# Dummy matmuls, an own semaphore, moved bias work and moved loads at the head of a one-core graph attention and MoE kernel

## The edit

TensorE runs 40 matmuls of 128 columns of ones into a bank that the fold overwrites, as soon as VectorE has set `ones_half`, now its first instruction. The first piece of Wq counts on its own semaphore, so that ScalarE splits it without waiting for the first piece of Wk. The bias columns are scaled, split and widened by GpSimd instead of VectorE, after the same six loads. GpSimd runs one `pow` on constants at its start. ScalarE issues the first rows of x and the first values between the two halves of the weight split, on its own queue; SyncE no longer issues them. ScalarE and VectorE read the first four folds, then split the first values, then read the last four folds. The gate weights are split after the bias rows.

```diff
-                        sp.dma_start(dst[:, o, :], src[o * P:(o + 1) * P, :]).then_inc(loaded[o], 16)
+                        sp.dma_start(dst[:, o, :], src[o * P:(o + 1) * P, :]
+                                     ).then_inc(wq0_loaded if src is Wq and o == 0 else loaded[o], 16)
...
-            load_group(0)
+            sp.dma_start(key_in, keyT_v[:, :, 0:GW]).then_inc(key_loaded, 16)
...
+            nc.gpsimd.memset(rstd[:, :], 1.0).then_inc(ident_step, 1)
+            pool.wait_ge(ident_step, 3)
+            nc.gpsimd.tensor_tensor(rstd[:, :], rstd[:, :], neg_half[:, :], ALU.pow)
...
+            pool.wait_ge(b_loaded, 16 * 6)
+            nc.gpsimd.tensor_scalar(bm_row, bm_row, WS * WS, None, ALU.mult)
+            splits = ((bk_col, bk_split), (bv_col, bv_split), (bq_col, bq_split))
+            for col, _ in splits:
+                last = nc.gpsimd.tensor_scalar(col[:, :], col[:, :], WS, None, ALU.mult)
+            last.then_inc(b_scaled, 1)
+            pool.wait_ge(b_scaled, 1)
+            for col, split in splits:
+                last = nc.gpsimd.tensor_copy(split[:, :, 0], col[:, :])
+            last.then_inc(b_hi, 1)
+            pool.wait_ge(b_hi, 1)
+            for col, split in splits:
+                last = nc.gpsimd.tensor_tensor(split[:, :, 1], col[:, :], split[:, :, 0], ALU.subtract)
+            last.then_inc(b_hi, 1)
+            pool.wait_ge(b_hi, 2)
+            for wide, split in ((bk_wide, bk_split), (bv_wide, bv_split)):
+                for h in range(2):
+                    last = nc.gpsimd.tensor_copy(wide[:, h, :, :], split[:, :, h:h + 1].to_broadcast([P, KC, P]))
+            last.then_inc(bias_cols_wide, 1)
...
-            def split_weights(pairs, loaded):
+            def split_weights(pairs, loaded, alone=None):
                 for o in range(KC):
-                    act.wait_ge(loaded[o], 32)
-                    for dst, src in pairs:
+                    for i, (dst, src) in enumerate(pairs):
+                        if alone and o == 0:
+                            act.wait_ge(loaded[o] if i else alone, 16)
+                        elif i == 0:
+                            act.wait_ge(loaded[o], 32)
                         nc.scalar.activation(dst[:, 0, o, :], src[:, o, :], ACT.Copy, scale=WS).then_inc(w_hi, 1)
 
-            split_weights(((wq, wq_raw), (wk, wk_raw)), wqk_loaded)
+            split_weights(((wq, wq_raw), (wk, wk_raw)), wqk_loaded, wq0_loaded)
+            nc.scalar.dma_start(x_in, x_groups[:, 0:GT, :]).then_inc(x_loaded, 16)
+            nc.scalar.dma_start(val_in, valueT_v[:, :, 0:GW]).then_inc(val_loaded, 16)
             split_weights(((wv, wv_raw), (wmT, wmT_raw)), wvm_loaded)
...
-            for i in range(2 * KC):
-                act.wait_ge(fold_mm, i + 1)
...
+            for i in range(KC):
+                fold_high(i)
...
             split_values(0)
+            for i in range(KC, 2 * KC):
+                fold_high(i)
...
+            nc.vector.memset(ones_half[:, :], 1.0).then_inc(ones_ready, 1)
             nc.vector.memset(ones[:, :], 1.0).then_inc(ones_ready, 1)
...
-            for wide, col in ((bk_wide, bk_col), (bv_wide, bv_col)):
-                for k in range(KC):
-                    nc.vector.tensor_scalar(wide[:, 0, k, :], ones[:, :], col[:, k:k + 1], None, ALU.mult)
...
-                    nc.vector.scalar_tensor_tensor(wide[:, 1, k, :], ones[:, :], col[:, k:k + 1], wide[:, 0, k, :],
-                                                   ALU.mult, ALU.subtract)
...
+            for i in range(KC):
+                fold_low(i)
             spread(0)
             split_values(0)
+            for i in range(KC, 2 * KC):
+                fold_low(i)
             mean_shift(0)
             for s in range(GT):
                 low_rows(0, s)
             bias_rows()
+            split_gate_weights()
...
+            pe.wait_ge(ones_ready, 1)
+            for _ in range(WARM):
+                nc.tensor.matmul(ps[:, 2 * KC - 1, 0:P], ones_half[:, :], ones_half[:, :], start=True, stop=True)
             fold(0, wq, wk)
```

More of the change, by code:

```diff
@@ L57, in graph_attention_moe_kernel @@
     LEAD, PAIRS = 33, 6
+    WARM = 40
     AT_ONCE = 3
@@ L197, in graph_attention_moe_kernel @@
         bq_split = sb("bq_split", [P, KC, 2], F16)
+        bk_split = sb("bk_split", [P, KC, 2], F16)
+        bv_split = sb("bv_split", [P, KC, 2], F16)
         bg_all = sb("bg_all", [P, E], F32)
@@ L296, in graph_attention_moe_kernel @@
         wqk_loaded, wvm_loaded, be_loaded = w_be_loaded[:KC], w_be_loaded[KC:], w_be_loaded
-        BE_LOADED = 32 + 16
+        BE_LOADED = [16 + 16] + [32 + 16] * (2 * KC - 1)
         w_hi = sem("w_hi")
@@ L336, in graph_attention_moe_kernel @@
         q_stored = sem("q_stored")
-        q_loaded = sem("q_loaded")
+        wq0_q_loaded = sem("wq0_q_loaded")
+        wq0_loaded, q_loaded = wq0_q_loaded, wq0_q_loaded
         x_odd_q1_loaded = sem("x_odd_q1_loaded")
@@ L478, in load_rows @@
                              ).then_inc(x_odd_loaded if g in ODD else x_loaded, 16)
[L480 to L483, removed]
             def load_values(g):
@@ L746, in _ @@
             nc.gpsimd.memset(neg_half[:, :], -0.5).then_inc(ident_step, 1)
-            pool.wait_ge(ident_step, 2)
+            nc.gpsimd.memset(rstd[:, :], 1.0).then_inc(ident_step, 1)
+            pool.wait_ge(ident_step, 3)
+            nc.gpsimd.tensor_tensor(rstd[:, :], rstd[:, :], neg_half[:, :], ALU.pow)
             nc.gpsimd.memset(tri[:, :], 1.0).then_inc(ident_step, 1)
             nc.gpsimd.memset(pad_row[:, :], 0.0).then_inc(ident_step, 1)
-            pool.wait_ge(ident_step, 4)
+            pool.wait_ge(ident_step, 5)
             nc.gpsimd.affine_select(out=tri[:, :], in_=tri[:, :], compare_op=ALU.is_gt, fill=0.0, base=0,
@@ L849, in _, with fold_high @@
         def _(act):
-            def split_weights(pairs, loaded):
+            def split_weights(pairs, loaded, alone=None):
                 for o in range(KC):
-                    act.wait_ge(loaded[o], 32)
-                    for dst, src in pairs:
+                    for i, (dst, src) in enumerate(pairs):
[3 more added lines that the diff above has]
+                            act.wait_ge(loaded[o], 32)
                         nc.scalar.activation(dst[:, 0, o, :], src[:, o, :], ACT.Copy, scale=WS).then_inc(w_hi, 1)
-            split_weights(((wq, wq_raw), (wk, wk_raw)), wqk_loaded)
+            split_weights(((wq, wq_raw), (wk, wk_raw)), wqk_loaded, wq0_loaded)
+            nc.scalar.dma_start(x_in, x_groups[:, 0:GT, :]).then_inc(x_loaded, 16)
+            nc.scalar.dma_start(val_in, valueT_v[:, :, 0:GW]).then_inc(val_loaded, 16)
             split_weights(((wv, wv_raw), (wmT, wmT_raw)), wvm_loaded)
-            for i in range(2 * KC):
+            def fold_high(i):
                 act.wait_ge(fold_mm, i + 1)
@@ L1082, in settle @@
                 dve.sem_inc(wait_passed, 1)
+            nc.vector.memset(ones_half[:, :], 1.0).then_inc(ones_ready, 1)
             nc.vector.memset(ones[:, :], 1.0).then_inc(ones_ready, 1)
-            dve.wait_ge(ones_ready, 1)
+            dve.wait_ge(ones_ready, 2)
             def split_weights(pairs, first):
@@ L1095, in _, with split_gate_weights @@
             split_weights(((wv, wv_raw), (wmT, wmT_raw)), 2 * KC)
[L1097 to L1102, removed]
-            for wide, col in ((bk_wide, bk_col), (bv_wide, bv_col)):
-                for k in range(KC):
-                    nc.vector.tensor_scalar(wide[:, 0, k, :], ones[:, :], col[:, k:k + 1], None, ALU.mult)
[L1106 to L1109, removed]
-                    nc.vector.scalar_tensor_tensor(wide[:, 1, k, :], ones[:, :], col[:, k:k + 1], wide[:, 0, k, :],
-                                                   ALU.mult, ALU.subtract)
[L1112 to L1118, removed]
+            def split_gate_weights():
+                dve.wait_ge(b_loaded, 16 * 6)
+                nc.vector.tensor_scalar(wg_split[:, :, 0:E], wg[:, :, :], WS, None, ALU.mult).then_inc(wg_hi, 1)
+                dve.wait_ge(wg_hi, 1)
+                nc.vector.scalar_tensor_tensor(wg_split[:, :, E:2 * E], wg[:, :, :], WS, wg_split[:, :, 0:E],
+                                               ALU.mult, ALU.subtract).then_inc(wg_lo, 1)
             def split_values(g):
@@ L1122, in split_values, with fold_low @@
                 nc.vector.tensor_tensor(vT[:, 1], val_in, vT[:, 0], ALU.subtract).then_inc(val_lo, 1)
-            for i in range(2 * KC):
+            def fold_low(i):
                 dve.wait_ge(fold_hi, i + 1)
@@ L1595, in _ @@
                 if st.first < E:
-                    dve.wait_ge(be_loaded[st.first], BE_LOADED)
+                    dve.wait_ge(be_loaded[st.first], BE_LOADED[st.first])
                 block_bias(st)
@@ L1720, in scores @@
                 elif c == 0:
-                    pe.wait_ge(q_loaded, 16 if is0(t) else t * 16)
```

(1 more changed line is left out.)

## What the kernel has to compute

```python
def gnn(query, key, value, adj):                 # N = 4096 rows, D = 512
    q, k, v = query @ Wq.T + bq, key @ Wk.T + bk, value @ Wv.T + bv
    scores = (q @ k.T) / N ** 0.5 * adj
    scores = where(abs(scores) < 1e-5, -1e9, scores)
    return softmax(scores) @ v @ Wm.T + bm

def ffn(x):                                      # 8 experts, the best 2 of each row
    gate = softmax(x @ Wg + bg)
    ...                                          # keep the top 2, normalise them
    return sum over the 2 of gate_e * (x @ We[e].T + be[e])

x = x + gnn(layernorm(x), key, value, adj)
x = x + ffn(layernorm(x))
```

## Where the time went without the edit

| | before |
|---|---|
| median of 3 runs | 1777.81 us (1775.58 to 1778.45) |
| profiled execution, its own time | 1774.62 us |
| span of its trace | 1772.9 us |
| PE busy | 1752.0 us (99%) |
| VectorE busy | 1160.7 us (65%) |
| ScalarE busy | 746.3 us (42%) |
| GpSimd busy | 254.1 us (14%) |
| PE's share of the chain that ended last | 94% |
| PE's longest wait in the first 130 us | 6.4 us, for the first split weight pieces |

### Its profile

One profiled execution on the slowest core, in us unless ns is written; L12 is line 12 of the kernel. 1 busy time (PEld: TensorE's weight loads), 2 busy tenths in 40 slices (PEclk: granted clock), 3 DMA queues, 4 the chain that ended last, 5 costly groups with the idle time before them and its releaser, 6 DMA issues.

```text
span 1772.9 us, 32436 instructions
## 1 busy us (share of the span) xinstructions
PE 1752.0 (99%) x8486; PEld 805.6 (45%) x8486; DVE 1160.7 (65%) x3137; ACT 746.3 (42%) x1438; POOL 254.1 (14%) x285
## 2 busy tenths in 40 slices
PE   8999999999999999999999999999999999999997
PEld 3444444444444444444444444444444444444553
DVE  6988766666666666666666766666666666454443
ACT  4666454444444444444444344433333334323432
POOL 3000000000000000000000000000000000145664
PEclk9999999999999999999999999999999999999999
DMA  8788656767776777677666677788777778899994
GB/s 253 225 234 249 184 134 149 169 158 165 166 168 162 161 164 166 159 160 166 160 154 148 173 177 181 175 182 177 180 172 174 172 178 207 219 299 246 205 160 61
DMA packets 513107, 318.77 MB, mean 180 GB/s; under 512 B 402065, under 2 KB 418449, under 8 KB 513042
## 3 DMA queue, kind: packets, MB, share of 16 engines
q1 hardware_dynamic: 475442, 258.16, 61.6%
q0 software_dynamic: 16864, 34.70, 9.5%
q10 hardware_dynamic: 20736, 25.18, 4.9%
HBM read 151.10 MB, written 76.37 MB: 128 GB/s over the span
## 4 chain that ended last, share of the span: by engine, by line
PE 94%; DMA 3%; DVE 1%; issue 1%; ACT 1%; SPq 0%; POOLq 0%; POOL 0%; DVEq 0%; ACTq 0%
PE ps L1633 19%; PE ps L1635 19%; PE ps L1634 19%; PE ps L1739 12%; PE ps L1740 12%; PE ps L1741 12%; DMA out<-val_region,tok_ids 1%; PE ps L1813 1%; PE ps L1652 0%; PE ps L1653 0%; PE ps L1654 0%; DMA work<-q_scratch 0%; DMA turned_rows<-work 0%; PE ps L1749 0%; DVE work L1247 0%
## 5 line engine op out<-in xcount | busy, mean ns | idle before, releaser
L1633 PE MATMUL ps<-key_region,work 128*128 128x512 f16 (+1 forms) x1268 | 480.6, 379 | 0.6 <-DMA work<-q_scratch 0.6
L1635 PE MATMUL ps<-key_region,work 128*128 128x512 f16 (+1 forms) x1268 | 480.6, 379 | 0.0
L1634 PE MATMUL ps<-key_region,work 128*128 128x512 f16 (+1 forms) x1268 | 480.6, 379 | 0.0
L917 ACT ACTIVATE work<-work 128x512 f32<-128x512 f32 x256 | 161.2, 630 | 565.3 <-DVE work L1247 564.9
L1739 PE MATMUL ps<-val_region,work 128*128 128x512 f16 x1024 | 387.8, 379 | 3.7 <-DVE work L1289 1.8
L1741 PE MATMUL ps<-val_region,work 128*128 128x512 f16 x1024 | 388.0, 379 | 0.0
L1740 PE MATMUL ps<-val_region,work 128*128 128x512 f16 x1024 | 387.9, 379 | 0.0
L1247 DVE SCALAR_TENSOR_TENSOR work<-ps,r_cur,work 128x512 f32<-128x512 f32 x256 | 191.8, 749 | 148.9 <-PE ps L1635 135.4
L1269 DVE TENSOR_TENSOR work<-work 128x512 f16<-128x512 f32 x256 | 176.4, 690 | 72.2 <-ACT work L930 72.1
L1257 DVE CUSTOM_DVE_ANT_0 work<-work 128x512 f32<-128x512 f32 x256 | 177.3, 693 | 49.1 <-DVE work L1254 49.1
L925 ACT ACTIVATE work<-work,exp_bias 128x512 f32<-128x512 f32 x256 | 181.5, 709 | 63.6 <-DVE exp_bias L1265 56.9
(11 more groups left out here) (212 smaller groups left out, 1588.2 us busy)
## 6 DMA issues: line engine op xcount, KB each, us to landing
work<-in_adj SPq DMA_DIRECT2D x256, 256.0 KB, 2.9
turned_rows<-work SPq DMA_DIRECT2D x33, 256.0 KB, 3.1
work<-in_valueT SPq DMA_DIRECT2D x8, 1024.0 KB, 5.7
work<-in_keyT SPq DMA_DIRECT2D x8, 1024.0 KB, 5.5
q_scratch<-work SPq DMA_DIRECT2D x8, 1024.0 KB, 5.2
work<-q_scratch SPq DMA_DIRECT2D x32, 256.0 KB, 2.7
work<-in_x SPq DMA_DIRECT2D x32, 256.0 KB, 3.0
work<-in_WeT ACTq DMA_DIRECT2D x64, 128.0 KB
```

Source lines behind the costliest of these rows:

```text
L917: nc.scalar.activation(w[:, c * CW:(c + 1) * CW], s_adj[:, c % 2, :], ACT.Abs).then_inc(abs_done, 1)
L1633: nc.tensor.matmul(bank, st[0], mv[0], start=(k == 0), stop=False)
L1634: nc.tensor.matmul(bank, st[0], mv[1], start=False, stop=False)
L1635: last = nc.tensor.matmul(bank, st[1], mv[0], start=False, stop=(k == n - 1))
```

## Measured

New time over old: 1.0029, so close to no change.

The changed kernel took 1780.87 us (median of 16 runs, 1778.12 to 1784.76). The kernel before took 1775.88 us beside it (16 runs, 1774.3 to 1778.54). The ratio is 1.0029, 95% interval 1.0022 to 1.0037: 5.0 us slower.

The account below looks back on a forecast made before the run. PE was taken to bound the kernel: 94% of the waits chain, no gap from 6.38 through 120 us. At most 2.6 us won, less 1 to 1.5 for DMA, gave 1776.5 us, 1.3 below before; range 1774 to 1779.

Parts of the forecast that it names:

- The gain at the start: At PE's first matmuls: 2.1 us from ten slow matmuls, about 0.5 us from splitting Wq's piece alone; 2.6 us at most.
- I take back 1 to 1.5 us of the 2.6: Loads at 10 to 30 us: x and values beside the last weight pieces on full DMA engines cost 1 to 1.5 us.
- slack of 3.4 us: Last weight pair in the fold: low parts exist near 20.6 us, the fold wants them at 24.0, 3.4 us later.
- strongest way to the other side: Queues share evenly, bias columns reach GpSimd late: stall of 5 us against 2.6 won, 1780.2 us; no chance of its own.
- VectorE's bias work is off PE's path: Bias columns in the head: VectorE's 4.5 us of work is off PE's path, since PE has no gap there.

## Looking back

### Why the prediction was wrong

**The main cause.** ScalarE's early issue of the first rows and values, 2 MB, delayed the six small loads (the biases and the gate weights) on SyncE's queue: SyncE stood 6.4 us instead of 3.0 at the issue of one of them, and the last landed at 25.4 us instead of 20.7 at the latest. TensorE had finished its fold 2.2 us earlier and stood 6.4 us for the bias columns. With these two loads put back behind the small ones, and all else of the change kept, the wait was 0.33 us and the kernel took 1773.4 us instead of 1780.9.

**The gain at the start was right, nearly in size.** It was forecast as 2.6 us at most: 2.1 from ten slow matmuls made fast by 40 dummy matmuls ahead of them, 0.5 from the first weight piece taken alone. The fold started 0.7 us earlier and three matmuls stayed slow, 7 x 0.21 = 1.5 us: 2.2 us, and the fold did end 2.2 us earlier.

**The step that failed: "I take back 1 to 1.5 us of the 2.6".** This was the price set on the crowded DMA. It was worked out at the last weight pieces; that the bias columns wait behind the same loads was said, but got no price of its own. The weight pieces came 3.0 us later, inside the slack of 3.4 us that the prediction had worked out, and the fold did not wait. The small loads behind them had no such slack: to be ready when the fold ended at 26.95 us, GpSimd's 5.8 us of work had to begin by 21.1, and before the change the loads were there by 20.7. They came 4.7 us later, and the price was 6.4 us of standing. The prediction named this only as the strongest way to the other side, with 5 us of wait and 1780.2 us, above its own range of 1774 to 1779. It had the place and weighed it wrongly: the trace before already showed SyncE needing 8.8 us (9.77 to 18.58) to issue the six small loads. That the 1780.2 lies so near the measured 1780.9 is luck. It was counted from 1777.8 us, the median of three runs, 1.9 above that of the 16, so it meant 2.4 us more than before, and 5.0 were measured. To more than 0.2% slower, which came, the prediction gave 5 in 100.

**GpSimd's time was left out of the sum.** "VectorE's bias work is off PE's path" was true of the head in the old place, where it took 4.7 us and ended at 25.4, 3.8 us before TensorE's fold. GpSimd needs 5.8 us for the same when undisturbed: its product over one row of 512 takes 1.52 us where VectorE's took 0.41. In the changed kernel it needed 8.0 us, because its first copy ran beside VectorE's 128x2048 subtraction and took 3.30 us for the pair instead of 1.17. With that subtraction moved 2.3 us later, the first pair took 1.17 us and the second, which now met it, 3.24. That fits the Trainium skill, "SBUF — State Buffer", section "SBUF: two separate sides": VectorE with two SBUF inputs and a GpSimd operation that reads SBUF take turns at one port pair, each for its whole instruction. The collision came from the lateness: with the loads put back, GpSimd's copies were done at 27.4 us, before the subtraction at 30.7.

**The standstill cost more than its length.** Behind it the granted clock was 0.50, that is 1.2 GHz, and the bias products took 9.31 us instead of 7.34. With 30 dummy matmuls in the wait the clock stayed at 1.00 and they took 7.35. This 2.0 us is more than the 1.5 that the dummies at the start had won, and stood nowhere in the prediction. The Trainium skill, "TensorE: Matmul & The Clock Gate", section "What's actually happening", says that the clock follows how busy TensorE has been; the trace agrees, with 0.50 behind the standstill and 1.00 where the dummies filled it.

**The rival that fell.** That GpSimd is simply too slow for the bias columns would have left TensorE waiting with the loads put back too; it did not. With the columns back on VectorE and the loads left early, TensorE still waited 4.5 us and the kernel took 1780.7 us. The late loads cost this much without GpSimd; GpSimd added 1.9 us of waiting to it, and its placement won about as much back later, as the next paragraph says, so that the medians are the same.

**What the prediction did not see: the bias work on GpSimd won about 1.9 us, far behind the head.** In the kernel before, and in the one with the columns back on VectorE, TensorE takes 0.31 to 0.34 us instead of 0.22 at 14 steps from scores to values in attention, and 0.49 to 0.50 at one more. In the four kernels in which GpSimd makes the columns these steps take 0.22 to 0.25 us. So the changed kernel, 6.3 us behind the kernel before at attention's first product with the values, is 4.5 us behind after the last such step, and 3.6 at the last product. With the two loads put back, the lead over the kernel before grows from 1.0 to 3.0 us over these steps, of which 1.9 are left at the last product. That is one trace of each kernel, and the cause of the steps is open.

**What stays open.** The head is 6.3 us late and the profiled execution ends 7.8 us late, while the medians differ by 5.0. In that execution it is 3.6 us late at the end of attention, and then TensorE waited 4.1 us at the first expert blocks, 0.2 before. Single executions of the changed kernel differ by 6.6 us, and this part was not tried. Why SyncE stands 6.4 to 6.8 us at the issue of the bias `bv` with the two loads beside it, and 3.0 to 3.8 without, was not tried either. A rule that fits is in the Trainium skill, "DMA: Bandwidth & Descriptors", section "Queues, rings and completion order": a DMA engine takes turns between the queues that have work. The weight pieces that came 3.0 us later agree; no run here shows more of it.

### What to carry to other kernels

A load issued earlier on another queue is not free when the DMA engines are full: look for what lies on the delayed queue with the least slack. Here that was a few small loads, and not the big ones ahead of them. Price moved work on its new engine, and beside what VectorE will be running at that time. When TensorE must wait, add to the wait the slow matmuls behind it, or keep it busy. When a change moves work between engines, look at the whole run too: here a part was won hundreds of us behind the place that was changed.

### What was not expected of the hardware

- In the kernel before, the granted clock reads 1.00 from 6.3 to 10.2 us, while the matmuls there start 0.42 us apart. At the start of the program the spacing tells the pace, and the column does not.
- After the pause of 4.5 us with the columns on VectorE, four matmuls still ran 0.21 us apart, and only then, with TensorE at work, came the slow ones: the fall need not be seen at the first matmul behind a wait.
- GpSimd's `pow` on 128x4 values takes 1.05 us when it runs alone, its first use included, and 3.0 to 3.1 us in the three kernels in which it ran beside VectorE's 128x2048 subtraction (3.11 in the kernel before, and 3.03 with the loads put back, though `pow` had been used at the start there). The first-use call that the change adds at the start has nothing to hide there; `pow` was slow where it had that neighbour, and only there.
